# A vision tower on eight cores: zero products first on TensorE, more idle products, the sums of an image in two steps, and new instruction orders

## The chip, the cores and the metric

The kernel runs on the 8 cores of one Trainium2 chip, one program on all of them. The metric is the device time of the slowest core in microseconds (us). Each core does 8 of the 64 images and shares nothing with the others but the memory.

## The reference, cut to what matters

```python
pooled = x.reshape(B, 12, 14, 16, 14, 16).sum(axis=(3, 5))     # x: 64 x 12 x 224 x 224 float32
h = einsum('bcij,ce->bije', pooled, cw).reshape(B, 196, 192)
n = layernorm(h)
q, k, v = split(n @ W_qkv + b_qkv)                             # 192 -> 3 * 192
h = h + softmax(q @ k.T / sqrt(192)) @ v
n = layernorm(h)
h = h + gelu_tanh(n @ W0.T + b0) @ W1.T + b1                   # 192 -> 768 -> 192
```

W0, b0, W1 and b1 are weights times small mixes of nine coefficients. Since each token is a linear map of 12 pooled channels, the kernel works with 12 pooled sums per token and small matrices folded from the weights, and only the hidden layer has its full width of 768.

## The kernel before, in words

**The work.** A core loads its 8 images as 24 tiles `xs` of 128 x 1568 floats (six for each pair of images: for each of three kinds of tile, two halves). VectorE sums the pixels of a patch row (`reduce(g, part)`, 48 instructions on line 511), and TensorE finishes the pooling with small products against selection matrices `lanes` (`sum_rows`). An image then goes through a long chain with five engines in it: `copy_p` (ScalarE), `norm1` (VectorE), `root1` and `scale_p` (GpSimd), `turn_phat` (TensorE), `copy_phat` (ScalarE), `scores` (TensorE), `maxima` (VectorE), `exponentials` (ScalarE), `turn_probs`, `copy_probs`, `weigh`, `context` (VectorE), `turn_u`, `copy_u`, `apply_g2`, `norm2` (VectorE), `root2` and `scale_u` (GpSimd), `turn_uhat`, `copy_uhat`. Tokens then pass the hidden layer in five feeds, `FEEDS = ((0,1),(2,3),(4,5),(6,),(7,))`: for each of six blocks of 128 hidden units `hidden(f, t)`, `gelu(f, t)`, a high part and a low part of the result (`high_part`, `low_part`: GpSimd for the first ten of thirty units, VectorE for the others), and five products `project_hi`, `project_lo`. At the end of a feed `take_low` and `take_out` (ScalarE) and `join_out` (VectorE) bring the result to `out_a` and `out_b`, and `send` stores it.

**The setup.** Before the first image can pass `sum_rows`, small matrices are folded from the weights, in turns of TensorE and ScalarE: `turn_cw`, `coefficients0`, `queries_keys`, `token_matrix`, `lane_matrix`, each with a copy on ScalarE behind it. `turn_cw` waits for `cwc` from VectorE, which needs only the tensor `cr` that ScalarE's queue loads.

**The order.** Each engine runs a list written out by hand or by a planner (`SP_ORDER`, `DVE_ORDER`, `PE_ORDER`, `ACT_ORDER`, `POOL_ORDER`); every step waits on semaphores for its inputs, so a step that waits holds all behind it on its engine. SyncE issues all loads and stores in one queue. There are 12 buffers of `xs` (`XBUFS`), so load g waits for the reductions of load g - 12.

**Idle products.** `idle(bank, n)` issues n products of 128 x 128 by 128 x 120 whose result nobody reads; one is two instructions in the trace. They read the identity matrix, which is part of the tensor `cf`, so TensorE begins with a wait for `cf`:

```python
def idle_from():
    pe.wait_ge(cf_landed, 16)
...
def idle(bank, n):
    for _ in range(n):
        mm(ps[:, bank, 512 - IDLE_N:], ident, ident[:, 0:IDLE_N])
...
def idle_into(f, n):
    for _ in range(n):
        mm(ps[:, out_bank(f) + 1, 0:IDLE_N], nothing[:], ident[:, 0:IDLE_N], False, False)
```

Of the kernel before, what the change touches and what calls it, by code (L numbers as in the profile page):

```python
# [31 lines left out]
EMBED = 192  # L32
# [26 lines left out]
U_BY_DVE = frozenset({7})  # L59
HIGH_BY_DVE = frozenset(range(10, 30))  # L60
# [60 lines left out]
FILLS = 18  # L121
# [7 lines left out]
DVE_ORDER = (
    ("centre",), ("reduce", 0, 0), ("reduce", 0, 1), ("reduce", 1, 0), ("reduce", 1, 1), ("reduce", 2, 0),  # L130
    ("reduce", 2, 1), ("reduce", 3, 0), ("reduce", 3, 1), ("norm1", 0), ("reduce", 4, 0), ("reduce", 4, 1),
    ("reduce", 5, 0), ("reduce", 5, 1), ("reduce", 6, 0), ("maxima", 0), ("reduce", 6, 1), ("reduce", 7, 0),
    ("centre_basis",), ("reduce", 7, 1), ("norm1", 1), ("reduce", 8, 0), ("reduce", 8, 1), ("context", 0),
    ("reduce", 9, 0), ("reduce", 9, 1), ("stack_g2",), ("reduce", 10, 0), ("norm1", 2), ("maxima", 1),
    ("reduce", 10, 1), ("norm2", 0), ("reduce", 11, 0), ("reduce", 11, 1), ("context", 1), ("maxima", 2), ("norm1", 3),
    ("reduce", 12, 0), ("reduce", 12, 1), ("norm2", 1), ("reduce", 13, 0), ("stack_f",), ("maxima", 3), ("context", 2),
    ("reduce", 13, 1), ("reduce", 14, 0), ("norm2", 2), ("reduce", 14, 1), ("context", 3), ("reduce", 15, 0),
    ("reduce", 15, 1), ("norm2", 3), ("reduce", 16, 0), ("reduce", 16, 1), ("reduce", 17, 0), ("reduce", 17, 1),
    ("norm1", 4), ("reduce", 18, 0), ("reduce", 18, 1), ("norm1", 5), ("reduce", 19, 0), ("reduce", 19, 1),
    ("join_out", 0), ("reduce", 20, 0), ("reduce", 20, 1), ("reduce", 21, 0), ("maxima", 4), ("reduce", 21, 1),  # L140
    ("reduce", 22, 0), ("norm1", 6), ("reduce", 22, 1), ("reduce", 23, 0), ("reduce", 23, 1), ("maxima", 5),
# [103 lines left out]
def build(nc, x, rows, full, wqkv, wfc, wproj, out):  # L245
    with ExitStack() as ctx:
# [126 lines left out]
        def reduced_by(g):  # L373
            return sum(2 if t in HALVED else 1 for t in range(g + 1))
# [217 lines left out]
        def _(pe):  # L592
# [6 lines left out]
            def idle_from():  # L599
                pe.wait_ge(cf_landed, 16)  # L600
# [531 lines left out]
```

## Time and profile before

| | |
|---|---|
| three runs, device time of the slowest core | 113.29, 113.36, 115.62 us; median 113.36 |
| profiled execution, span of the slowest core (core 7) | 111.6 us |
| spans of the eight cores in it | 109.4 to 111.6 us |
| TensorE busy | 92.1 us, 83% of the span |
| VectorE, ScalarE, GpSimd busy | 77.9, 51.5, 54.1 us |

The span runs from the first to the last instruction of a core in the profiled execution, and no other time of that execution is at hand. The median of the runs is 1.8 us above it, which is what lies around the span. PE is TensorE's products, PEld its weight loads, DVE is VectorE, ACT ScalarE, POOL GpSimd, SP SyncE; a q behind a name is that engine's issuing of DMAs. Line 594 is the helper that issues every product, so products are told apart by their tiles. The ends of products are modelled and overlap; their starts are recorded. So the cost of a group of products is best read as the distance from its start to the start of the next group.

### The profile page before, as it was taken

The page shows a single profiled execution, that of the slowest core. Times are in us where ns is not written, and L with a number is a line of the kernel's source. Part 1 is how long each engine was busy: PE and PEld are TensorE (multiplying, and loading weights), DVE is VectorE, ACT ScalarE, POOL GpSimd, SP SyncE. Part 2 cuts the span into 40 slices and gives each one's busy share as a digit, 9 for nine tenths or more (in the row PEclk, how much of TensorE's full clock was granted, in tenths as well). Part 3 has the DMA queues.
Part 4 walks back from the last instruction along what each step waited for, and adds up shares of the span by engine and source line. Part 5 has one row for each costly group of instructions (what it writes and reads, how often), then busy time and mean ns, then how long its engine had stood idle before and what let it go on. Part 6 is the DMA issues. An engine that isn't in the chain of part 4 may idle for free.

```text
span 111.6 us, 1926 instructions; the slowest of 8 cores (109.4 to 111.6 us)
## 1 busy us (share of the span) xinstructions
PE 92.1 (83%) x654; PEld 83.5 (75%) x654; DVE 77.9 (70%) x185; ACT 51.5 (46%) x129; POOL 54.1 (48%) x127
## 2 busy tenths in 40 slices
PE   0000499989999899989989999689999899999970
PEld 0000499989989896979869989569898699999960
DVE  1144676000591699999999999999977738898841
ACT  4000001020001434346459864898997696548630
POOL 8910000000499228777853999999965651300000
PEclk9999999999999999999999999999999999999999
DMA  3999999999999999999999993030000030000221
GB/s 53 273 243 294 321 324 326 287 248 375 383 305 313 333 342 328 342 329 357 337 337 324 358 328 123 0 108 0 0 6 0 0 108 0 0 9 26 82 57 54
DMA packets 5128, 22.41 MB, mean 201 GB/s; under 512 B 623, under 2 KB 1711, under 8 KB 5118
## 3 DMA queue, kind: packets, MB, share of 16 engines
q1 hardware_dynamic: 5092, 22.19, 61.3%
q8 instruction: 5, 0.08, 0.3%
q10 hardware_dynamic: 26, 0.09, 0.3%
q14 instruction: 5, 0.04, 0.1%
HBM read 21.08 MB, written 1.20 MB: 200 GB/s over the span
## 4 chain that ended last, share of the span: by engine, by line
PE 52%; DVE 17%; POOL 14%; DMA 8%; issue 3%; SPq 2%; ACTq 1%; ACT 0%; POOLq 0%; DVEq 0%
PE ps L594 47%; DVE pooled L511 10%; DMA cf<-full 8%; POOL h_lo L1088 6%; PE ps L737 2%; POOL inv_std L1054 2%; PE ps L754 1%; POOL inv_std L1078 1%; PE ps L772 1%; SPq L431 1%; POOL phat_split L408 1%; DVE g_stack L496 1%; DVE f_stack L502 1%; POOL phat_split L405 1%; SPq L444 1%
## 5 line engine op out<-in xcount | busy, mean ns | idle before, releaser
L511 DVE TENSOR_REDUCE pooled<-xs 128x49 f32<-128x784 f32 x48 | 44.0, 959 | 5.6 <-DMA xs<-x 5.6
L594 PE MATMUL ps<-cf 128*128 128x120 f32 x98 | 19.5, 339 | 12.6 <-DMA cf<-full 12.6
L594 PEld LDWEIGHTS ps<-cf 128*128 128x128 f32 x98 | 16.6, 242 | 13.0 <-DMA cf<-full 12.6
L594 PE MATMUL ps<-h_hi,w_parts 128*128 128x392 f32 (+1 forms) x90 | 23.0, 320 | 0.0
L594 PE MATMUL ps<-h_lo,w_parts 128*64 128x392 f32 (+3 forms) x60 | 17.7, 317 | 0.1
L975 ACT ACTIVATE h_f<-ps 128x392 f32<-128x392 f32 (+1 forms) x30 | 12.9, 438 | 7.6 <-PE ps L594 6.7
L594 PEld LDWEIGHTS ps<-h_hi,w_parts 128*128 128x128 f32 x90 | 15.4, 190 | 0.6
L1069 POOL TENSOR_TENSOR u_split<-p_tok,zero 98x48 fp32r<-98x48 f32 x8 | 2.3, 282 | 26.4 <-ACT p_tok L920 26.4
L1078 POOL TENSOR_TENSOR inv_std<-var,minus_half 98x2 f32<-98x2 f32 x8 | 5.9, 740 | 9.4 <-DVE var L557 9.3
L1088 POOL TENSOR_TENSOR h_lo<-h_f,h_hi 128x392 fp32r<-128x392 f32 x10 | 10.3, 1041 | 0.0
L594 PEld LDWEIGHTS ps<-h_lo,w_parts 128*64 128x64 f32 (+1 forms) x60 | 9.7, 162 | 0.6 <-POOL h_lo L1088 0.4
L594 PE MATMUL ps<-uhat_stack,f_stack 128*128 128x392 f32 (+1 forms) x30 | 9.7, 342 | 0.0
L586 DVE TENSOR_TENSOR h_lo<-h_f,h_hi 128x196 fp32r<-128x196 f32 (+1 forms) x20 | 8.5, 440 | 0.3
L520 DVE TENSOR_TENSOR prod<-p_tok,ps 98x24 f32<-98x24 f32 x8 | 1.4, 172 | 10.2 <-ACT p_tok L920 10.2
L937 ACT ACTIVATE probs<-ps,neg_max 98x196 f32<-98x196 f32 x16 | 5.9, 424 | 2.9 <-DVE neg_max L527 2.9
L594 PEld LDWEIGHTS ps<-lanes,pooled 128*98 128x98 f32 x64 | 7.1, 182 | 0.0
L580 DVE CAST h_hi<-h_f 128x196 fp32r<-128x196 f32 (+1 forms) x20 | 6.0, 304 | 1.5 <-ACT h_f L975 1.3
L594 PE MATMUL ps<-lanes,pooled 128*98 128x38 f32 x64 | 7.1, 261 | 0.0
L527 DVE TENSOR_REDUCE neg_max<-ps 98x2 f32<-98x392 f32 x8 | 4.5, 560 | 3.5 <-PE ps L594 3.5
L1054 POOL TENSOR_TENSOR inv_std<-var,minus_half 98x2 f32<-98x2 f32 x8 | 5.6, 700 | 2.6 <-DVE var L523 2.6
L853 ACT COPY cwt<-ps 96x64 f32<-96x64 f32 x1 | 0.2, 208 | 13.9 <-PE ps L594 13.9
L594 PE MATMUL ps<-phat_tok,probs_t 98*98 98x14 f32 x64 | 6.6, 233 | 0.0
(129 smaller groups left out, 180.2 us busy)
## 6 DMA issues: line engine op xcount, KB each, us to landing
xs<-x SPq DMA_DIRECT2D x24, 784.0 KB, 20.1
out<-out_a SPq DMA_DIRECT2D x3, 196.0 KB, 1.9
w0t<-wfc SPq DMA_DIRECT2D x1, 576.0 KB, 19.2
w_f<-wproj SPq DMA_DIRECT2D x1, 576.0 KB, 22.8
wqkv_sb<-wqkv SPq DMA_DIRECT2D x1, 432.0 KB, 8.3
out<-out_b SPq DMA_DIRECT2D x3, 98.0 KB, 2.1
out<-out_a SPq DMA_DIRECT2D x2, 98.0 KB, 1.7
out<-out_b SPq DMA_DIRECT2D x2, 49.0 KB, 2.2
```

What stands on the lines that cost most here:

```text
L511: dve.tensor_reduce(pooled[:, g, at], xs[:, g % XBUFS, at], AX.X, ALU.add).then_inc(reduced, 1)
L527: dve.tensor_reduce(neg_max[:, i % SLOTS], ps[0:HALF, i % SLOTS, 0:2 * TOKENS].rearrange("p (h k) -> p h k", h=2), AX.X, ALU.max, negate=T ...
L580: dve.tensor_copy(h_hi[:, slot, at], h_f32[:, slot, at]).then_inc(late_h_hi, 1)
L586: dve.tensor_tensor(h_lo[:, slot, at], h_f32[:, slot, at], h_hi[:, slot, at].bitcast(F32), ALU.subtract).then_inc(late_h_lo, 1)
L594: return pe.matmul(o, a, b, start=start, stop=stop)
L737: last = pe.transpose(ps[:, s, at:at + HALF], parts.bitcast(F32), ident[0:HALF, 0:HALF])
L937: last = act.activation(probs[:, s, h], ps[0:HALF, s, TOKENS * h:TOKENS * (h + 1)], ACT.Exp, bias=neg_max[:, s, h:h + 1])
L975: last = act.activation(h_f32[:, unit % H_BUFS, 0:columns(f)], summed_h, ACT.Gelu_apprx_tanh)
L1054: pool.tensor_tensor(inv_std[:, i % SLOTS, 0], var[:, i % SLOTS, 0], minus_half[:], ALU.pow).then_inc(inv1_ready, 1)
L1069: pool.tensor_tensor(hi, p.unsqueeze(2).broadcast_to(twice), no.unsqueeze(2).broadcast_to(twice), ALU.add).then_inc(p_hi_ready, 1)
L1078: pool.tensor_tensor(inv_std[:, i % SLOTS, 1], var[:, i % SLOTS, 1], minus_half[:], ALU.pow).then_inc(inv2_ready, 1)
L1088: pool.tensor_tensor(h_lo[:, slot, at], h_f32[:, slot, at], h_hi[:, slot, at].bitcast(F32), ALU.subtract).then_inc(h_lo_ready, 1)
```

## The change

- `nothing`, a tile of zeros, grows from 128 x 128 to 128 x 512 and is filled by GpSimd's very first instruction of the step `fill`. `idle_from` is gone. TensorE begins with `warm(4)`, four products of 128 x 128 by 128 x 512 on zeros, which wait for that fill only.
- All idle products read `nothing` on both sides. There are 112 of them where there were 61 (five products that led the list are replaced by `warm`). 49 of the 112 stand ahead of `scores(0)` (18 before), 94 ahead of `hidden(0, 0)` (49 before), 18 behind it (12 before).
- `own_out(1)`, a wait for both halves of a feed's result, is gone; `idle_free(f, n)` is idle products that wait for `out_b` of feed f.
- `sum_rows(i)` becomes `sum_rows(i, 0)` and `sum_rows(i, 1)`, one for each half of an image, each with its own increment of `summed`; `copy_p` waits for both.
- SyncE issues `wqkv` first, then load 0, `full` (which is `cf`), the biases, loads 1 to 6, `wfc`, loads 7 to 11, `wproj`, the others. Before it was load 0, `wqkv`, the biases, load 1, `full`, loads 2 to 5, `wfc`, 6, 7, `wproj`.
- There is code for feeds without high and low parts (`PLAIN`, `project_plain`, `take_b`), but `PLAIN` is empty, so nothing of it is issued; every step of the feeds is as before.
- The orders of all engines are new. The steps in them are the same but for those named above. The number of reductions ahead of some of VectorE's steps, before and after:

| step | before | after | step | before | after |
|---|---|---|---|---|---|
| `norm1(0)` | 8 | 9 | `context(2)` | 27 | 31 |
| `maxima(0)` | 13 | 13 | `context(3)` | 30 | 31 |
| `centre_basis` | 15 | 13 | `norm2(2)` | 29 | 35 |
| `context(0)` | 18 | 17 | `norm2(3)` | 32 | 35 |
| `stack_g2` | 20 | 17 | `norm1(4)` | 36 | 40 |
| `stack_f` | 27 | 21 | `join_out(0)` | 40 | 40 |
| `norm2(1)` | 26 | 27 | `maxima(4)` | 43 | 44 |

The core of the diff:

```diff
-FILLS = 18
+FILLS = 17
 SP_ORDER = (
-    ("load", 0), ("load_wqkv",), ("load_biases",), ("load", 1), ("load_full",), ("load", 2), ("load", 3), ("load", 4),
-    ("load", 5), ("load_wfc",), ("load", 6), ("load", 7), ("load_wproj",),
+    ("load_wqkv",), ("load", 0), ("load_full",), ("load_biases",), ("load", 1), ("load", 2), ("load", 3), ("load", 4),
+    ("load", 5), ("load", 6), ("load_wfc",), ("load", 7), ("load", 8), ("load", 9), ("load", 10), ("load", 11),
+    ("load_wproj",), ...
 PE_ORDER = (
-    ("idle_from",), ("idle", 3, 5), ("turn_cw",), ("idle", 3, 2), ("coefficients0",), ("idle", 3, 4), ("queries_keys",),
-    ("token_matrix",), ("idle", 3, 2), ("lane_matrix",), ("idle", 3, 1), ("sum_rows", 0), ("coefficients1",),
-    ("bases",), ("idle", 3, 2), ("turn_phat", 0), ("idle", 3, 2), ("scores", 0), ...
+    ("warm", 4), ("turn_cw",), ("coefficients0",), ("idle", 3, 10), ("queries_keys",), ("idle", 3, 14),
+    ("token_matrix",), ("idle", 3, 1), ("lane_matrix",), ("idle", 3, 10), ("sum_rows", 0, 0), ("sum_rows", 0, 1),
+    ("idle", 3, 10), ("coefficients1",), ("bases",), ("turn_phat", 0), ("idle", 3, 4), ("scores", 0), ...
 ACT_ORDER = (
...
-    ("gelu", 4, 1), ("gelu", 4, 2), ("take_low", 3), ("gelu", 4, 3), ("take_out", 3), ("gelu", 4, 4), ("gelu", 4, 5),
-    ("take_out", 4), ("take_low", 4),
+    ("gelu", 4, 1), ("gelu", 4, 2), ("gelu", 4, 3), ("gelu", 4, 4), ("gelu", 4, 5), ("take_low", 3), ("take_out", 3),
+    ("take_low", 4), ("take_out", 4),
...
-        nothing = sb("nothing", [128, 128])
+        nothing = sb("nothing", [128, 512])
...
-            def idle_from():
-                pe.wait_ge(cf_landed, 16)
+            def warm(n):
+                pe.wait_ge(blank, 1)
+                for _ in range(n):
+                    mm(ps[:, 3], nothing[:, 0:128], nothing[:])
...
-                    mm(ps[:, bank, 512 - IDLE_N:], ident, ident[:, 0:IDLE_N])
+                    mm(ps[:, bank, 512 - IDLE_N:], nothing[:, 0:128], nothing[:, 0:IDLE_N])
...
+            def idle_free(f, n):
+                pe.wait_ge(*out_b_done(f))
+                for _ in range(n):
+                    mm(ps[:, out_bank(f) + 1, 512 - IDLE_N:], nothing[:, 0:128], nothing[:, 0:IDLE_N])
-            def sum_rows(i):
+            def sum_rows(i, h):
...
-                for h in range(2):
-                    o = ps[0:HALF, s, SUMS * h:SUMS * (h + 1)]
-                    pe.wait_ge(reduced, reduced_by(max(own, shared) + h))
-                    mm(o, pooled[:, own + h], lanes[:, 0], True, False)
-                    last = mm(o, pooled[:, shared + h], lanes[:, 1 + odd], False, True)
-                last.then_inc(summed, 1)
+                o = ps[0:HALF, s, SUMS * h:SUMS * (h + 1)]
+                pe.wait_ge(reduced, reduced_by(max(own, shared) + h))
+                mm(o, pooled[:, own + h], lanes[:, 0], True, False)
+                mm(o, pooled[:, shared + h], lanes[:, 1 + odd], False, True).then_inc(summed, 1)
...
-                act.wait_ge(summed, i + 1)
+                act.wait_ge(summed, 2 * i + 2)
...
             def fill():
+                pool.memset(nothing[:], 0.0).then_inc(blank, 1)
                 pool.memset(phat_tok[:], 0.0).then_inc(filled, 1)
```

## Rows read from the trace of the kernel before

**Rows 1.** The page: busy share of 40 slices of 2.8 us each.

```profile
PE   0000499989999899989989999689999899999970
...
DVE  1144676000591699999999999999977738898841
...
PEclk9999999999999999999999999999999999999999
DMA  3999999999999999999999993030000030000221
```

**Rows 2.** TensorE in order of time, 12 to 38 us: start, length, instructions.

```profile
12.60 2.49 PE L594 MATMUL ps<-cf 128*128 128x120 f32 x10 [12.60 <-DMA cf<-full]
15.01 1.49 PE L594 MATMUL ps<-cr,cwc 12*96 12x32 f32 x8
...
18.32 2.06 PE L594 MATMUL ps<-cf 128*128 128x120 f32 x8
20.17 2.66 PE L594 MATMUL ps<-cwt,wqkv_sb 96*96 96x32 f32 x16
23.18 0.38 PE L594 MATMUL ps<-qkt 96*12 96x1 f32 x8 [0.35 <-ACT qkt L863]
...
27.37 1.43 PE L594 MATMUL ps<-lanes,pooled 128*98 128x38 f32 x8
28.74 2.72 PE L594 MATMUL ps<-mix_in,cr 9*128 9x4 f32 x12
...
33.05 1.65 PE L594 MATMUL ps<-wqkv_sb,cwt_ctx 96*128 96x192 f32 x4
...
37.02 1.29 PE L594 MATMUL ps<-cf 128*128 128x120 f32 x10
```

**Rows 3.** VectorE in order of time, 5 to 41 us, with the wait ahead.

```profile
5.59 0.35 DVE L474 SCALAR_TENSOR_TENSOR cwc<-cw_mean,cr 12x192 f32<-12x192 f32 x1
...
14.64 1.84 DVE L511 TENSOR_REDUCE pooled<-xs 128x49 f32<-128x784 f32 x2 [0.52 <-DMA xs<-x]
...
29.16 0.18 DVE L520 TENSOR_TENSOR prod<-p_tok,ps 98x24 f32<-98x24 f32 x1 [9.86 <-ACT p_tok L920]
...
37.22 0.57 DVE L527 TENSOR_REDUCE neg_max<-ps 98x2 f32<-98x392 f32 x1 [3.29 <-PE ps L594]
...
39.45 0.34 DVE L486 TENSOR_REDUCE basis_mean<-ps 32x1 f32<-32x192 f32 x1
...
40.42 0.95 DVE L511 TENSOR_REDUCE pooled<-xs 128x49 f32<-128x784 f32 x1
```

**Rows 4.** The same ten instructions on core 0, then on core 5.

```profile
36.05 2.38 PE L594 MATMUL ps<-cf 128*128 128x120 f32 x10
```
```profile
36.01 1.29 PE L594 MATMUL ps<-cf 128*128 128x120 f32 x10
```

**Rows 5.** Busy time by stretch: PE, PEld, DVE, ACT, POOL, granted clock, DMA.

```profile
37.00:59.30 22.30, 21.12 (x178) 18.33 (x178) 21.61 (x47) 10.54 (x28) 13.33 (x35) 1.00 0.99 340
...
80.10:108.10 28.00, 27.42 (x220) 25.21 (x218) 21.93 (x79) 18.95 (x48) 8.85 (x21) 1.00 0.10 29
```

**Rows 6.** Busy time of VectorE by stretch, granted clock, DMA share, GB/s.

```profile
66.00:69.00 3.00, 2.97 (x6) 1.00 0.53 211
```

**Rows 7.** The last reductions on VectorE, then TensorE's first hidden products.

```profile
77.37 2.71 DVE L511 TENSOR_REDUCE pooled<-xs 128x49 f32<-128x784 f32 x3
```
```profile
59.30 0.60 PE L594 MATMUL ps<-uhat_stack,f_stack 128*128 128x392 f32 x2
...
67.98 0.43 PE L594 MATMUL ps<-uhat_stack,f_stack 128*128 128x392 f32 x1
```

**Rows 8.** All engines, the last microseconds.

```profile
107.75 0.28 PE L594 MATMUL ps<-h_lo,w_parts 128*128 128x196 f32 x1
108.06 0.43 ACT L985 ACTIVATE out_a<-ps,b_proj 128x196 f32<-128x196 f32 x1 [1.48 <-PE ps L594]
108.51 0.32 ACT L993 COPY out_b_low<-ps 64x196 f32<-64x196 f32 x1
...
108.87 0.41 DVE L566 SCALAR_TENSOR_TENSOR out_b<-ps,b_proj,out_b_low 64x196 f32<-64x196 f32 x1 [1.42 <-ACT out_b_low L993]
```

More of the change, by code:

```diff
@@ L59 @@
 U_BY_DVE = frozenset({7})
+PLAIN = frozenset()
+PLAIN_UNITS = frozenset(HT * f + t for f in PLAIN for t in range(HT))
+SPLIT_UNITS = tuple(u for u in range(HT * 5) if u not in PLAIN_UNITS)
 HIGH_BY_DVE = frozenset(range(10, 30))
@@ L135 @@
[L135 to L139, printed above, removed]
@@ L150 @@
[L150 to L152 removed]
+    ("reduce", 2, 1), ("reduce", 3, 0), ("reduce", 3, 1), ("reduce", 4, 0), ("norm1", 0), ("reduce", 4, 1),
+    ("reduce", 5, 0), ("reduce", 5, 1), ("reduce", 6, 0), ("centre_basis",), ("maxima", 0), ("reduce", 6, 1),
+    ("reduce", 7, 0), ("norm1", 1), ("reduce", 7, 1), ("reduce", 8, 0), ("stack_g2",), ("context", 0),
@@ new lines @@
+    ("idle", 3, 1), ("sum_rows", 2, 1), ("idle", 3, 2), ("idle", 7, 2), ("idle", 3, 2), ("turn_probs", 1),
+    ("idle", 3, 1), ("apply_g2", 0), ("idle", 7, 1), ("weigh", 1), ("idle", 3, 1), ("turn_phat", 2), ("idle", 3, 3),
+    ("idle", 7, 2), ("scores", 2), ("sum_rows", 3, 0), ("sum_rows", 3, 1), ("idle", 7, 1), ("turn_u", 1),
+    ("idle", 7, 1), ("turn_probs", 2), ("idle", 7, 4), ("add_resid", 0), ("idle_into", 0, 1), ("turn_phat", 3),
+    ("idle_into", 0, 1), ("apply_g2", 1), ("idle_into", 0, 2), ("scores", 3), ("weigh", 2), ("idle_into", 0, 2),
@@ new lines @@
+    ("project_lo", 0, 1), ("project_lo", 0, 2), ("project_lo", 0, 3), ("turn_uhat", 2), ("turn_uhat", 3),
+    ("sum_rows", 5, 1), ("project_hi", 0, 5), ("hidden", 1, 0), ("project_hi", 0, 4), ("project_lo", 0, 4),
+    ("project_lo", 0, 5), ("hidden", 1, 1), ("hidden", 1, 2), ("idle_free", 0, 2), ("hidden", 1, 3),
+    ("idle_free", 0, 1), ("add_resid", 1), ("idle_into", 1, 3), ("turn_phat", 4), ("idle_into", 1, 1),
+    ("turn_phat", 5), ("project_hi", 1, 2), ("scores", 4), ("project_hi", 1, 0), ("sum_rows", 6, 0),
@@ L371, in nth, with nth_split, splits_before @@
             return sum((j in late) == (i in late) for j in range(i + 1))
+        def nth_split(unit, late):
+            return sum((j in late) == (unit in late) for j in SPLIT_UNITS if j <= unit)
+        def splits_before(f):
+            return sum(g not in PLAIN for g in range(f))
         def reduced_by(g):
```

205 lines of the change are left out of this document (113 added, 92 removed).

## The prediction, made before the changed kernel ran

> **What bounds the kernel now.** I read the page's slices first [rows 1]. DMA is full from the second slice to about 67 us, VectorE is full from 38 us to 80 us but has three empty slices between 20 and 28 us, and TensorE looks full from 12.6 us on. A full TensorE says little here, since idle products count as busy. So I followed VectorE, whose list ties the 48 reductions to the chain of the images. Its idle time in the first 38 us has two large pieces: 9.86 us until `norm1(0)` gets `p_tok`, and 3.29 us until `maxima(0)` gets its scores [rows 3]. Both are waits for TensorE. From `maxima(0)` at 37.22 us VectorE runs almost without a gap (21.61 of 22.30 us in the next stretch [rows 5]) to the end of the last reduction, 77.37 + 2.71 = 80.08 us [rows 7]. The transfers are done well ahead of it: in the stretch from 66 to 69 us DMA is busy for 0.53 of 3 us, so the stream ends near 67.6 us [rows 6]. VectorE is 12.5 us behind the input, and 13.15 us of waits made that lag. From 80.08 us to TensorE's last product at 107.75 + 0.28 = 108.03 us the chains of images 4 to 7 and four images' hidden layer take 27.95 us, with TensorE busy for 27.42 of 28 us [rows 5, 8].
>
> TensorE's setup is what VectorE waits for. It starts at 12.60 us, when `cf` lands, though `cwc` was ready at 5.94 us [rows 2, 3]. And it is slow: ten idle instructions take 15.01 - 12.60 = 2.41 us at its start, eight take 20.17 - 18.32 = 1.85 us, while ten of the same form fill 1.29 us at 37.02 us [rows 2]. That is 0.24 us each against 0.13. The clock column says 1.00 throughout [rows 1], but the rows of cores 0 and 5 show what happens: the same ten instructions, started within 0.04 us of each other, take 2.38 us on one and 1.29 us on the other [rows 4]. I read this as the lower level (1.2 GHz) up to about 36 to 38 us and the higher (2.4 GHz) after it, with no record in the column before the rise. What TensorE did before it rose: from 33.05 us on products of 192, 120 and 98 columns; ahead of that it was just as continuously busy, mostly with 4 to 38 columns, and stayed low [rows 2].
>
> Here a rule meets a row. The Trainium skill, "TensorE: Matmul & The Clock Gate", Part 1, says that the throttled clock is the default and that sustained matmul activity releases it. The row at 18.32 us still shows the slow pace behind nearly 6 us of unbroken issue, so here it was not enough that products followed each other. By the plain rule most of the setup would already have been fast, and zero products would bring little beyond their earlier start; by the rows it was slow to its end, and half of its time is there to be won.
>
> **The change part by part.**
>
> 1. The start. `nothing` is filled first; the nearest fill, `phat_tok` with as many columns, takes half a microsecond, so `warm` begins near 1.3 us. One idle product of 120 columns takes 2 x 0.24 us at the lower level; scaled by columns, four of 512 are at most 4 x 0.48 x 512 / 120 = 8.2 us there, and half that if the clock rose at once. I take the end at 7.0 us (bounds 5.9, when `cwc` is ready, and 9.5). What stood ahead of the rise in the trace were wide products, as those of `warm` are, so I expect the rise in it or just behind it.
>
> 2. The setup at the higher level. From `turn_cw` to `scores(0)` the products that do work fill 37.02 - 15.01 = 22.0 us less the idle ones (13 of them at 0.48 = 6.2 us), so 15.8 us at the lower level, 7.9 at the higher. The new list puts 49 idle products between: 49 x 0.26 = 12.7 us. With 7.0 that is 27.6 us, and four hand-overs to ScalarE that the idle products don't cover may add 0.3 us. So `maxima(0)` starts near 28.0 us instead of 37.22. Inputs are not late for it: `sum_rows(0, ...)` falls near 20.5 us, and load 2 is reduced by 14.64 + 1.84 = 16.5 us [rows 3], with the same bytes ahead of it in the new queue. `wqkv` now goes first, the biases fourth with less ahead of them than `cf` had at 12.6 us; I put them at 9 to 10 us and `queries_keys` at 10.6. If they land later, `queries_keys` waits, and the 14 idle products and everything behind move with it.
>
> 3. VectorE after that. The same work as before between `maxima(0)` and the last reduction, less `centre_basis` (40.42 - 39.45 = 0.97 us [rows 3]), which is now ahead of it: 80.08 - 37.22 - 0.97 = 41.9 us, so 69.9 us. The stream sets the other bound: 67.6 us and two reductions of 0.92 give 69.4 us. These two meet, so what lies early on VectorE may wait for loads 7 to 9 for a while; I take 70.5 us for the end of the last reduction, 9.6 us earlier than before. The bounds are 69.4 and 73.
>
> 4. The hidden layer. `hidden(0, 0)` follows `norm2(1)` and `weigh(3)`; one more reduction is ahead and `centre_basis` is behind it no more, so it moves from 59.30 us to about 50 us. `hidden(1, 0)` moves less: `norm2(3)` has 35 reductions ahead and not 32, 3 x 0.92 = 2.8 us, so from 67.98 [rows 7] to about 61.5 us. Feed 1 thus has some 3 us less lead over the last reduction. The stretch behind has room for a part of that; I charge 1.0 us (bounds 0 and 3). The new wait of `idle_free(0, ...)` for `join_out(0)` holds `hidden(1, 3)`, `add_resid(1)` and `turn_phat(4)` behind it; `add_resid(1)` waited for the same in the old list, so I charge nothing, and 1 us if VectorE is late with it.
>
> 5. Six more idle products behind `hidden(0, 0)`: 6 x 0.26 = 1.6 us if none falls into a wait. Most stand where a result is awaited: 0 taken, 1.6 as the bound. The split of `sum_rows` adds eight increments and no product; it costs nothing and frees TensorE from waiting with a half in hand. Reading zeros on both sides leaves size and form as they are.
>
> 6. The end. `take_low(4)` now goes ahead of `take_out(4)`; on the path to the last store it was 108.51 - 108.06 = 0.45 us behind it [rows 8]. That is 0.4 us off.
>
> Sum: 70.5 + 27.95 + 1.0 = 99.5 us for the last product; the old tail, 111.6 - 108.03 = 3.6 us, less 0.4, gives a span of 102.7 us. The profiled execution's span was 111.6 us and the median of the runs 113.36, 1.76 us above it. So 104.4 us, 9 us or 8% less.
>
> **The rivals.**
>
> A. The clock rises in `warm`, but falls again in the sparse parts of the setup (12 rows, 1 to 38 columns), or rises late. For it: it was low through 20 us of mostly narrow products [rows 2]. Against it: once high, the trace shows no stretch at the lower pitch among equally narrow products between 37 and 59 us, where idle ones stood between. A lapse over the setup's middle third, 7 us at the higher pace, costs 7 us at most; with a shorter one I put the case at 3 to 5 us, 107.4 to 109.4. The Trainium skill's same page says that an idle stretch brings the lower clock back, which by itself fits this case; no row of before shows a fall.
>
> B. Slower than before: zero products do not lift the clock, nor do the idle ones on zeros behind them. Then the setup is 1.3 + 8.2 + 15.8 + 49 x 0.48 = 48.8 us, and `maxima(0)` comes at 49 instead of 37.2 us, 11.6 us late; with the rest moved likewise, 125 us. The point from which it decides: of the 39.3 us of low-level work behind `warm` half is given back from the moment of the rise, so it is slower than before if that moment lies behind about 25 us. Against it: idle products of this form were among those ahead of the rise in the trace; for it: those read the identity, and no row shows products with zeros on both sides.
>
> C. The lag is made up again: VectorE meets the stream, waits in its fixed order for loads and for ScalarE, and feed 1 with its later `norm2(3)` pushes the tail. This takes 3 and the 3 us bounds of points 3 and 4: 2.5 + 2.0 = 4.5 us, 108.9 at the end, 106.5 to 109 as the case.
>
> D. The tail shrinks too, as the new order puts `norm2(5)` and thus feed 2 ahead: at most 2 us, and with the earliest ends of 3 and 4 about 101.
>
> **How the numbers follow.** Forecast case (102.5 to 106.5): 0.50. A: 0.14. B: 0.04. C: 0.18. D (100.5 to 102.5): 0.12. What remains, 0.02, is for a gain eaten up entirely, at about the old time. The range 101 to 109 holds the forecast case, most of A, C and D, and leaves out about 2 in 10. A change of 2% (2.3 us) is about what a measurement here can tell from none: faster 0.92, same 0.03, slower 0.05.
>
> **What would show it.** Right: idle instructions at 0.13 us each from about 8 us on; `sum_rows(0)` near 20 us; `maxima(0)` near 28 us; the last reduction near 70.5 us; the first hidden product near 50 us. The wait of 9.86 us at `norm1(0)` shrinks to a few tenths. Wrong: a pitch of 0.24 anywhere after 9 us (A, B); `queries_keys` waiting for the biases; VectorE waits for `xs` after 30 us beyond 2 us in sum, or more than 30 us from the last reduction to the last product (C).

## The result, and the profile after

The forecast was 104.4 us with a range of 101 to 109. The median of six runs of the changed kernel is 113.81 us (111.55 to 115.50), that of before beside it 113.75; the ratio is 0.984, with a 95% interval of 0.980 to 0.989. The plain medians lie closer together than the ratio says: a ratio here is of the faster runs of both kernels, and none is given where too few of them were left. Three of the six runs of the changed kernel took 115.3 to 115.5 us. In each of these, one or two cores alone took 113.5 to 113.7 us, at a mean granted clock of 0.925, and the shortest core took 106.4 to 107.0 us; no trace of such a run of this kernel is at hand. So in its better half the change gains 1.6% where 8% was forecast, in the median of all runs it gains nothing, and the time lies outside the range. The prediction had given 0.02 to a gain eaten up entirely.

The profiled execution took 111.55 us, its span was 109.8. Its page, the slices of TensorE, VectorE, granted clock and DMA, which answers to [rows 1]:

```profile
PE   5999999999399999979989987999969999999960
...
DVE  1126478392876989996999994989894739798870
...
PEclk9999999999967999999999999999999999999999
DMA  1999999999999999999999997400000030002112
```

TensorE works from the first slice on, VectorE's three empty slices between 20 and 28 us are gone, and there is a notch in the clock row at 30 to 35 us. The cores are now unlike each other, where before they lay within 2.2 us at a clock of 0.99 to 1.00:

```profile
core 0: 106.4 us, clock 0.998
...
core 3: 108.3 us, clock 0.977
...
core 5: 109.8 us, clock 0.982
```

Cores 1, 2, 4, 6 and 7 lie between 106.5 and 108.0. I read core 0 first, on which the clock held. TensorE in order of time, which answers to [rows 2] and to the first hidden products and the last product of [rows 7, 8]:

```profile
1.32 6.48 PE L619 MATMUL ps<-nothing 128*128 128x512 f32 x8 [1.32 <-POOL nothing L1051]
7.73 0.86 PE L619 MATMUL ps<-cr,cwc 12*96 12x32 f32 x8
...
8.85 2.49 PE L619 MATMUL ps<-nothing 128*128 128x120 f32 x20
11.18 1.47 PE L619 MATMUL ps<-cwt,wqkv_sb 96*96 96x32 f32 x16
...
20.15 0.80 PE L619 MATMUL ps<-lanes,pooled 128*98 128x38 f32 x8
...
52.27 0.43 PE L619 MATMUL ps<-uhat_stack,f_stack 128*128 128x392 f32 x1
...
61.99 0.43 PE L619 MATMUL ps<-uhat_stack,f_stack 128*128 128x392 f32 x1
...
102.56 0.27 PE L619 MATMUL ps<-h_lo,w_parts 128*128 128x196 f32 x1
```

Its VectorE, which answers to [rows 3, 7]: `norm1(0)`, `maxima(0)`, `join_out(0)`, one `u_split` behind the last reduction, and the last reduction itself.

```profile
21.30 0.18 DVE L545 TENSOR_TENSOR prod<-p_tok,ps 98x24 f32<-98x24 f32 x1 [1.52 <-ACT p_tok L961]
...
27.94 0.57 DVE L552 TENSOR_REDUCE neg_max<-ps 98x2 f32<-98x392 f32 x1
...
64.30 0.62 DVE L591 SCALAR_TENSOR_TENSOR out_b<-ps,b_proj,out_b_low 64x392 f32<-64x392 f32 x1 [1.39 <-ACT out_b_low L1043]
...
71.37 1.84 DVE L536 TENSOR_REDUCE pooled<-xs 128x49 f32<-128x784 f32 x2
...
75.92 1.26 DVE L572 TENSOR_TENSOR u_split<-u_tok,u_split 98x24 fp32r<-98x24 f32 x1
```

On core 0 the setup came nearly as forecast: idle products at 0.12 us, `sum_rows(0)` at 20.15, `maxima(0)` at 27.94. Behind it things part. The last reduction ends at 73.21, so from `maxima(0)` it is 45.3 us where the forecast had 42.5. From there to the last product, 102.83, it is 29.6 us, where before it was 27.95 and the forecast 28.95.

Core 5, the slowest, loses more in two places. First VectorE, at load 6 and behind it, then TensorE, then the same window on core 0 and on core 5 (its length, busy PE, PEld, DVE, ACT, POOL, granted clock, DMA share, GB/s):

```profile
27.79 0.97 DVE L536 TENSOR_REDUCE pooled<-xs 128x49 f32<-128x784 f32 x1 [2.48 <-DMA xs<-x]
...
29.64 0.55 DVE L552 TENSOR_REDUCE neg_max<-ps 98x2 f32<-98x392 f32 x1
```
```profile
29.85 0.25 PE L707 MATMUL ps<-cf,basis_c 32*96 32x32 f32 x2 [1.68 <-DVE basis_c L515]
...
32.57 1.86 PE L619 MATMUL ps<-nothing 128*128 128x120 f32 x8
```
```profile
30.00:35.00 5.00, 5.00 (x35) 3.88 (x33) 4.68 (x12) 1.14 (x5) 3.08 (x11) 1.00 0.99 337
```
```profile
30.00:35.00 5.00, 5.00 (x35) 4.97 (x34) 4.05 (x7) 1.70 (x5) 4.53 (x7) 0.66 1.04 377
```

The reduction of load 6 stands ahead of `centre_basis` and `maxima(0)` in VectorE's list, and the load is late by 2.5 us. TensorE waits 1.68 us for `basis_c`, and then the granted clock is at the lower of its two levels (1.2 GHz) for a while: eight idle instructions take 1.86 us where core 0 has eight in 1.07. Cores 3 and 7 fell earlier and without a wait, at 25 to 28 us, where TensorE had just issued 16 instructions of 4 and 1 columns. This is core 3: the length of the window, busy TensorE, clock, DMA share and GB/s.

```profile
24.00:30.00 6.00, 6.00 (x38) 0.72 1.01 307
```

On core 5 the last reduction ends at 74.72 + 1.83 = 76.55 us. The miss of 109.8 - 102.7 = 7.1 us on the slowest core is thus made of 1.6 at `maxima(0)`, 4.4 from there to the last reduction (2.8 of them as on core 0; of the other 1.6, by VectorE's waits, 0.9 are for ScalarE's `g_hi` behind TensorE's slow stretch and 0.7 for one more late load), 0.7 in the tail, and 0.4 at the end. This accounts for the fastest of the six runs. The median is 2.3 us above it.

### The profile page after: what moved, and what is told of

Read it like the earlier page. It is cut to its first block, busy times and chain, and to the rows that moved or that the text cites. A ratio compares the mean times of both kernels' runs of the same rounds, so it can differ in the third digit from the quotient of the medians.

```text
span 109.8 us, 2145 instructions; the slowest of 8 cores (106.4 to 109.8 us)
## 1 busy us (share of the span) xinstructions
PE 99.9 (91%) x764; PEld 89.4 (81%) x764; DVE 79.4 (72%) x185; ACT 50.2 (46%) x129; POOL 54.4 (50%) x127
## 4 chain that ended last, share of the span: by engine, by line
PE 46%; DMA 20%; DVE 12%; POOL 6%; SPq 4%; ACT 4%; issue 4%; ACTq 0%; DVEq 0%
PE ps L619 39%; DMA xs<-x 20%; POOL h_lo L1138 4%; DVE pooled L536 3%; SPq L456 3%; PE ps L782 3%; DVE u_split L572 2%; PE ps L765 2%; DVE neg_max L552 1%; PE ps L817 1%; ACT probs L978 1%; POOL inv_std L1128 1%; PE ps L800 1%; ACT h_f L1017 1%; DVE f_stack L527 1%
## 5 line engine op out<-in xcount | busy, mean ns | idle before, releaser
L619 PE MATMUL ps<-nothing 128*128 128x120 f32 (+1 forms) x232 | 40.8, 313 | 2.1 <-POOL nothing L1051 1.3
L619 PEld LDWEIGHTS ps<-nothing 128*128 128x128 f32 x232 | 32.2, 202 | 5.8 <-issue 3.1
L619 PEld LDWEIGHTS ps<-uhat_stack,f_stack 128*128 128x128 f32 x30 | 5.5, 190 | 1.4 <-ACT h_hi L1019 0.9
L619 PEld LDWEIGHTS ps<-phat_tok,probs_t 98*98 98x98 f32 x64 | 6.3, 167 | 0.2
L968 ACT CAST phat_rows<-ps 128x392 fp32r<-128x392 f32 x8 | 3.9, 489 | 4.2 <-PE ps L765 4.1
L1083 POOL TENSOR_TENSOR w0t<-w0t,coef 97x1536 f32<-97x1536 f32 x1 | 2.8, 2765 | 5.6 <-issue 5.6
## 6 DMA issues: line engine op xcount, KB each, us to landing
w_f<-wproj SPq DMA_DIRECT2D x1, 576.0 KB, 28.2
```

The source lines that it names most:

```text
L619: return pe.matmul(o, a, b, start=start, stop=stop)
L968: act.copy(phat_rows[:, i % SLOTS].rearrange("p b n -> p (b n)"), ps[:, i % SLOTS, PHAT_AT:PHAT_AT + 2 * TOKENS]).then_inc(phat_rows_ready, 1)
```

## The experiments

All were timed against before. "Start" means that TensorE begins on zeros instead of waiting for `cf`.

**1. The start and `warm` alone, the old lists behind.**

```
-    ("idle_from",), ("idle", 3, 5), ("turn_cw",), ...
+    ("warm", 4), ("turn_cw",), ...
-                    mm(..., ident, ident[:, 0:IDLE_N])
+                    mm(..., nothing[:, 0:128], nothing[:, 0:IDLE_N])
```

> The kernel before with one part of the change: zero products first, all idle products on zeros, no wait for cf at the head; every list as before but for that head (13 idle products between turn_cw and the first scores and not 49). Theory W (warm lifts the clock and the early start and the pitch carry the gain): the clock rises by 8 us, the first maxima come near 25 us or as early as load 4 and basis allow, so 26 to 29 us against 36 to 37, and the last reduction near 71 us. Rival L (sparse setup lets the clock fall again, which the 36 further idle products are there for): the clock column shows a stretch at 0.5 between 10 and 25 us on most cores, and the first maxima come at 29 to 33 us.

Measured: 111.4 us, ratio 0.983 (0.979 to 0.987). One edit out of many does all that the whole change does. `maxima(0)` starts at 27.5 to 30.1 us on the cores, although the clock had gone back to its lower level behind `warm`. This is core 1, whose last product ends at 98.21 us (span 101.8):

```profile
12.00:27.00 15.00, 13.44 (x71) 12.45 (x69) 9.39 (x12) 1.87 (x10) 4.96 (x9) 0.52 0.99 321
27.00:32.00 5.00, 5.00 (x37) 4.85 (x36) 4.39 (x10) 1.36 (x5) 3.04 (x6) 0.72 1.02 354
32.00:60.00 28.00, 27.49 (x222) 24.71 (x223) 27.32 (x60) 16.80 (x42) 22.05 (x48) 1.00 1.00 335
```

So half of my reason for the gain, the setup at the higher clock, isn't needed for it. Cores 0 and 5 took 109.2 and 109.9 us, with a second low stretch from 41 us on; cores 2 and 4 had one too and took 106.4 and 106.3 us.

**2. The new setup with the old lists, a miss of my own making.**

> The changed kernel's head (warm, 49 idle products, its load order) up to the first scores, and behind it the lists of before on all engines, sums of an image split but back to back. Theory O (the new lists behind the setup lose what the setup gains, by waits of VectorE and by feed 1 being later): from the first maxima to the last reduction 42 to 43.5 us instead of 45.3 on core 0, and from there to the last product 28 us instead of 29.6, so undisturbed cores have spans of 102 to 104 us. Rival S (once VectorE has met the input stream, any list gives the lag back): 44 to 46 us and spans of 106 us or more.

Measured: 118.4 us, 1.045 (1.041 to 1.049). I had kept the new queue of transfers, in which `wproj` comes behind load 11, with GpSimd's old order, which wants it before image 1. On core 0 GpSimd waits for it, and VectorE behind that:

```profile
41.22 2.12 POOL L1094 TENSOR_TENSOR w_f<-w_f,coef 128x1152 f32<-128x1152 f32 x1 [9.89 <-DMA w_f<-wproj]
```
```profile
48.54 0.18 DVE L542 TENSOR_TENSOR prod<-p_tok,ps 98x24 f32<-98x24 f32 x1 [10.44 <-ACT p_tok L963]
```

It tells nothing of the lists; it tells what an order that is only half moved costs.

**3. The changed kernel without `warm`.**

```
-    ("warm", 4), ("turn_cw",), ...
+    ("warm", 0), ("turn_cw",), ...
```

> The changed kernel without the four zero products at the head, all else the same, so TensorE begins with turn_cw near 6 us and the first idle products behind it. Theory W (warm is what lifts the clock early): the clock rises only in or behind the idle products of the setup, 12 to 16 us, and the first maxima come 2 to 4 us later than with warm. Rival (any of the idle blocks does it as well): the rise falls near 10 us, the first maxima stay within 1 us of 28, and the time within 0.5 us of the changed kernel's.

Measured: 114.84 us (110.39 to 115.15), no ratio. The clock rose at 11.0 to 13.1 us on seven cores, where with `warm` it rose at 4.3 to 7.4. On the five cores without a fall behind it, `maxima(0)` came at 28.05 to 28.9 us and the span was 106.6 to 108.0 us; with `warm`, such cores have 27.85 to 28.95 and 106.4 to 108.0 us. On them `warm` buys nothing. The three others took 112.2 to 113.3 us. Cores 0 and 7 were low again from 26 to 37 us, and on core 3 the clock rose at 20.8 us only and `maxima(0)` came at 34.84. So with 49 idle products in it, the setup does depend on the clock; with the 13 of the old list (kernel 11) it doesn't. Three of the four runs took 114.8 us or more, three of six with `warm`; whether `warm` makes such runs rarer stays open.

**4. `centre_basis` and `maxima(0)` ahead of load 6.**

```
-    ("reduce", 6, 0), ("centre_basis",), ("maxima", 0),
+    ("centre_basis",), ("maxima", 0), ("reduce", 6, 0),
```

> The changed kernel with centre_basis and the first maxima ahead of the reduction (6, 0) on VectorE, so neither waits behind load 6. Theory B (TensorE's idle 1.7 us ahead of turn_basis comes from that load, and the clock's fall on core 5 followed it): the wait ahead of turn_basis shrinks below 0.6 us, the first maxima come at 28 us on every core, and fewer cores show a fall of the clock after 27 us; the slowest core gains 1 to 3 us. Rival (the falls come from the narrow products of the setup): cores still fall near 25 to 31 us as often, and the spans move by less than 0.5 us.

Measured: 111.64 us, 0.984 (0.981 to 0.988). `maxima(0)` is at 28.1 to 28.2 us on all eight cores: the step was repaired. The time was not: four cores had a low stretch from 27 to 34 us, their VectorE waited 2.1 us more than that of the others up to the last reduction, and they took 109.2 to 110.0 us. Two more were low from 25 to 28 us and lost next to nothing by it. These and the two without a fall took 106.9 to 107.2 us, so the cost of the lists stays.

**5. The new opening, all old lists behind it, the old queue too.**

> The changed kernel's head (warm, 49 idle products up to the first scores) with the lists of before behind it on all engines, and this time its load order too. Theory O (the new lists behind the setup cost VectorE waits and a longer tail): 42 to 43.5 us from the first maxima to the last reduction on cores whose clock holds, 27.9 us from there to the last product against 29.6, and spans of 102 to 103 us on them. Rival S (once VectorE is ahead, the lag is given back whatever the list): 45 us or more. The clock falls on some cores behind 36 us, where sum_rows(2) waits for its reductions with TensorE idle, as it did with warm alone.

Measured: 110.92 us, 0.975 (0.964 to 0.986). Core 3 comes out as the change was forecast to: 102.4 us against 102.7. Its `maxima(0)`, its last reduction and its last product:

```profile
28.16 0.57 DVE L549 TENSOR_REDUCE neg_max<-ps 98x2 f32<-98x392 f32 x1 [1.12 <-PE ps L616]
...
68.28 2.71 DVE L533 TENSOR_REDUCE pooled<-xs 128x49 f32<-128x784 f32 x3
```
```profile
98.56 0.28 PE L616 MATMUL ps<-h_lo,w_parts 128*128 128x196 f32 x1
```

From 28.16 to 70.99 it is 42.8 us and then 27.85 to the end, as before the change ([rows 3, 7, 8]: 42.86 and 27.95). With the new lists the same stretches are 45.3 and 29.6. The new lists cost 4.2 us behind `maxima(0)`, although `centre_basis`, 1 us of work, has moved ahead of it. The other seven cores took 106.5 to 109.7 us with a low stretch that began at 41 to 43 us and lasted 3.4 or 6.8 us, with a wait of TensorE of 2.7 to 3.5 us for `sum_rows(2, 1)` there.

**6 and 7. Idle products on the identity, not on zeros,** in kernel 1 and in the changed kernel.

> The kernel with warm alone and the lists of before, its idle products read the identity again from behind token_matrix on (cf has landed by then), as those of before did. Theory Z (products on zeros count less for the clock than those on data): the clock falls on fewer cores than with zeros, mean granted clocks of 0.95 and more against 0.87 to 0.93. Rival N (what is multiplied does not matter, TensorE's idle time does): clocks of 0.87 to 0.93 as before, falls at the same places, time within 0.5 us of the run with zeros.

> The changed kernel with its idle products on the identity from behind queries_keys on; size, number and place unchanged. Theory Z: no core falls near 25 or 31 us, all spans 106.4 to 107.5 us, time near 108.5 us. Rival N: cores at a mean clock of 0.96 with spans of 109 to 110 us and some at 0.925 with 113.6 us as often as with zeros.

Measured: 111.95 us, 0.983 (0.976 to 0.991), and 111.7 us, 0.981 (0.970 to 0.991), with the low stretches where they were. Whether the idle products multiply zeros or the identity made no difference.

**8 to 10. Moving TensorE's work about.** Kernel 8 takes `sum_rows(2, *)` behind `scores(1)` in kernel 5; kernel 9 spreads kernel 4's idle products among its narrow products and puts seven instead of three ahead of `turn_basis`; kernel 10 is kernel 5 with both, with `maxima(0)` ahead of load 6 and `context(0)` one reduction later.

```
-    ("sum_rows", 2, 0), ("sum_rows", 2, 1), ("turn_u", 0), ("idle", 3, 1), ("scores", 1), ...
+    ("turn_u", 0), ("idle", 3, 1), ("scores", 1), ("idle", 3, 1), ("sum_rows", 2, 0), ("idle", 3, 1), ("sum_rows", 2, 1), ...
```

> The kernel of the new head and old lists, with sum_rows(2, 0) and sum_rows(2, 1) behind the scores of image 1 with one idle product ahead of each, where they stood ahead of turn_u(0). Theory I (TensorE's wait of some 3 us at sum_rows(2) lets the clock fall near 41 us): the wait is gone, no core falls between 38 and 48 us, and the slowest core gains 3 to 5 us over the version without it. Rival: the falls come elsewhere in that stretch and stay.

> The version with centre_basis and the first maxima early, and the setup's idle products moved to where the clock was seen to fall: the ten ahead of coefficients1 become four ahead of it, four between it and bases and two behind; ahead of turn_basis stand seven where three stood behind it. Theory F (the falls at 25 to 31 us follow the stretch of coefficients1, bases and the wait for basis_c, in which TensorE streams little): no core falls between 20 and 35 us, all spans 106.3 to 107.5 us, time near 108.5 us with no run above 110. Rival (the falls do not hang on that stretch): mean clocks of 0.96 and spans of 109 us on several cores as before.

> The new head with its idle products spread in the same way, the lists of before behind it with small moves: wfc behind load 6, the first maxima ahead of reduction (6, 0), context(0) one reduction later, three idle products ahead of each half of sum_rows(2). If the clock holds: last reduction at 70.5 to 71.5 us, tail 27.9 us, spans of 102 to 103 us on all cores and a time of 104 to 105 us, which is what was forecast for the change. If the earlier lists leave TensorE waiting elsewhere: falls between 38 and 50 us, slowest core 107 to 110 us.

Measured: 112.6 us, 115.2 us (113.4 to 115.5), both without a ratio, and 112.24 us with 0.986 (0.979 to 0.992). None helped; the low stretches went elsewhere. In kernel 9, core 3 fell a second time, in the tail, behind a wait for `u_split`, with which it needs 32.8 us from the last reduction to the last product instead of 29.6:

```profile
79.11 0.52 PE L800 MATMUL ps<-cf,u_split 98*128 98x98 f32 x2 [0.94 <-DVE u_split L572]
```
```profile
80.00:86.00 6.00, 6.00 (x33) 5.96 (x32) 2.07 (x8) 2.53 (x7) 1.18 (x3) 0.50 0.01 3
```

All three treat the fall where it shows. What TensorE waits for ahead of it was still to be found.

**11. The start alone,** kernel 1 with `("warm", 0)`.

> The kernel before with idle products on zeros and no wait for cf at its head, but without the four zero products: only the earlier start, all lists as before. Theory W (the clock carries the gain in the setup): TensorE starts near 6 us and stays at the lower level up to 28 us or later, the first maxima come at 30 to 32 us. Rival D (in the setup the input stream is the bound, the clock matters little there): the first maxima come at 27.5 to 30 us as with warm, and the time is within 1 us of the version with warm, 111.4 us.

Measured: 111.38 us, 0.968 (0.961 to 0.976). TensorE begins at 5.13 us instead of 12.60, at the lower pace until 28 to 30 us (`queries_keys` takes 2.66 us), and still `maxima(0)` comes at 27.90 on core 5. There VectorE has waited 2.71 us for load 6 just before: the input sets this point. And here the cores showed what stood ahead of the falls. Core 0, with VectorE, then GpSimd, then TensorE, then the windows:

```profile
35.47 2.91 DVE L547 TENSOR_TENSOR u_split<-u_tok,u_split 98x24 fp32r<-98x24 f32 x1
```
```profile
35.58 2.76 POOL L1051 TENSOR_TENSOR w_parts<-w_f,w_parts 128x768 fp32r<-128x768 f32 x2
```
```profile
40.18 0.88 PE L594 MATMUL ps<-lanes,pooled 128*98 128x38 f32 x4 [2.65 <-DVE pooled L511]
```
```profile
41.00:46.00 5.00, 5.00 (x27) 5.00 (x27) 4.13 (x9) 1.26 (x4) 3.43 (x10) 0.50 0.96 330
```

And core 5, VectorE, GpSimd, and the same window:

```profile
34.78 0.34 DVE L547 TENSOR_TENSOR u_split<-u_tok,u_split 98x24 fp32r<-98x24 f32 x1
```
```profile
35.05 2.77 POOL L1051 TENSOR_TENSOR w_parts<-w_f,w_parts 128x768 fp32r<-128x768 f32 x2
```
```profile
41.00:46.00 5.00, 4.80 (x46) 4.36 (x44) 4.80 (x13) 3.12 (x9) 3.91 (x13) 1.00 0.98 332
```

The same small operation, the last of `context(0)`, takes 0.34 us where it is over when GpSimd's `split_w1` begins, and 2.91 us where the two meet. On the six cores where it took over 2.5 us the clock fell and the span was 107.8 to 108.8 us, on the two others it held and they took 104.0 and 102.6. The held VectorE doesn't always bring the fall: in kernel 1, on cores 6 and 7, `u_split` took 2.91 and 2.61 us, TensorE waited 2.65 and 2.90 us, the clock held, and the spans were 104.9 and 105.0 us. The Trainium skill, "SBUF — State Buffer", "Who interferes with whom", says that a VectorE instruction with two inputs in SBUF contends with a GpSimd instruction that reads SBUF, that the one issued second is blocked, and that a reduction never is. The trace agrees: `u_split`, with both inputs in SBUF, is stretched, and on core 5 two 128x784 reductions beside the same GpSimd work take 0.97 and 0.96 us, as they do without it. In the order it agrees too if GpSimd's instruction ahead of `split_w1` is counted: on core 0 that one ran from 35.30 to 35.61 us, and `u_split` began at 35.47.

**12 to 14. `split_w1` in twelve pieces,** in kernels 11, 1 and 5.

```
-                    pool.tensor_tensor(w1_parts[:, :, low_at:low_at + n], ...)
+                    for t in range(HT):
+                        pool.tensor_tensor(w1_parts[:, t, low_at:low_at + n], ...)
```

> The early start without wide zero products (e11_start_alone), and GpSimd's split_w1 cut from two instructions of 768 and 384 columns (1.81 and 0.99 us) into twelve of 128 and 64 columns. Theory (VectorE is held by GpSimd): in e11_start_alone VectorE's last operation of context(0) (u_split, 98x24) took 2.5 to 3.0 us on six cores, where it met split_w1, and those six cores are 107.8 to 108.8 us long; on cores 1 and 5 it took 0.22 and 0.34 us, and they are 104.0 and 102.6 us long. If the stretched operation makes TensorE wait about 2.7 us at sum_rows(2) and that wait lowers the clock until about 47 us, then with short pieces u_split takes at most 0.6 us on every core, no TensorE wait over 1 us stands at sum_rows(2), the granted clock stays at the upper level behind 31 us, all cores are 102 to 104.5 us long and the time is 104.5 to 106.5 us. Rival (the clock falls there for another reason, or the pieces hold VectorE as long as the whole did): most cores stay at 107 to 109 us and the time at 110 to 111.5 us.

> The kernel before with warm and the zero idles (e1_warm_only) and split_w1 in twelve pieces. Theory (held VectorE): as in e12_start_alone_chopped the falls at 40 to 48 us go; what stays is the fall at 11 to 14 us behind warm, which the input stream covers, so the cores are 102 to 104.5 us long and the time is 104.5 to 106.5 us, the same as without warm. Rival (warm leaves something behind that lowers the clock later): falls at 40 us stay on some cores and the time is 109 us or more.

> The new opening of TensorE's list with warm and all its idles, the old lists behind it (e5_new_head_old_lists), and split_w1 in twelve pieces. Theory (held VectorE): in e5_new_head_old_lists seven cores had u_split at 2.4 to 3.0 us and lengths of 106.5 to 109.7 us, core 3 had it at 0.22 us and a length of 102.4 us; now all cores come out like core 3, 102 to 104 us, and the time is 104.5 to 106.5 us. Rival (the wait at sum_rows(2) has another cause): u_split is short, TensorE still waits about 3 us at sum_rows(2,1), and the time stays at 110 to 111 us.

Measured: 111.44 us with 0.980 (0.976 to 0.985), 110.35 us without a ratio, and 111.82 us with 0.983 (0.976 to 0.989). Short pieces didn't free VectorE. Core 4 of kernel 12:

```profile
35.78 4.05 DVE L547 TENSOR_TENSOR u_split<-u_tok,u_split 98x24 fp32r<-98x24 f32 x1
```
```profile
35.60 4.18 POOL L1052 TENSOR_TENSOR w_parts<-w_f,w_parts 128x128 fp32r<-128x128 f32 x12
```

Here VectorE stood for the whole series, and the series was longer, 4.18 us instead of 2.76. On the five other cores of kernel 12 where the two met, `u_split` took 2.60 to 2.76 us and ended with the sixth of the twelve pieces, the last of 128 columns. The Trainium skill's section named above says that the blocked engine waits for the whole instruction of the other; by that it would have waited for a piece of 0.45 us. Here the measurement decides: it waited for six, or for all twelve. The cure was wrong, and it left open whether the theory was.

**15. The changed kernel with the old orders from about 60 us on.**

> The changed kernel up to about 60 us, and from there the orders of the kernel before: TensorE from turn_phat(4) on, VectorE from norm1(4) on, ScalarE from behind copy_p(5) on, GpSimd from low_part(0,4) on. Theory (the new order of the later part costs what the forecast missed): the stretch from the last reduction to the last product goes back from 29.6 to 27.9 us, VectorE's wait of 1.4 us for out_b_low ahead of join_out(0) goes, so the stretch from maxima(0) to the last reduction is 43.5 to 44.2 us on a core whose clock holds, and such a core is 102.8 to 104 us long instead of 106.4. Falls of the clock before 35 us stay, so the time of the slowest core is 107.5 to 109.5 us. Rival (the tail is longer because of the earlier part, for instance the work that image 3 and chunk 1 leave over): the tail stays at 29 us or more and the cores at 106 us.

Measured: 111.9 us (111.6 to 117.1), no ratio, cores 107.5 to 109.8. The tail is 27.7 to 27.9 us again, and the wait for `out_b_low` is gone. But the seam made a new wait, 3.3 us for `p_tok` on core 1, and all cores had a low stretch of 3.4 us that began at 68 to 71 us, so nothing is won:

```profile
62.30 0.18 DVE L544 TENSOR_TENSOR prod<-p_tok,ps 98x24 f32<-98x24 f32 x1 [3.27 <-ACT p_tok L965]
```

The 1.7 us of the tail thus come from the order of that part. That they don't come from what is late ahead of it is shown by kernel 3 as well: on its core 0 VectorE waited 2.5 us more before the last reduction than on an undisturbed core, and the tail was 29.6 us all the same. Within the tail the traces show this: by their records, TensorE issues 227 instructions there on core 0 of the changed kernel, where before it issued 217, six more of idle products and four more of `turn_phat`, and it waits 0.95 us where it waited 0.50. It waits for the `u_split` at 75.92 us shown above, which takes 1.26 us instead of 0.18 beside this `low_part` on GpSimd:

```profile
76.12 1.01 POOL L1138 TENSOR_TENSOR h_lo<-h_f,h_hi 128x392 fp32r<-128x392 f32 x1
```

So the changed kernel has the collision of kernel 11 too, at another place. No run removed it there.

**16 to 18. `split_w1` kept off `context(0)`,** in kernels 11, 5 and 1. One line:

```
                 pool.wait_ge(w1_hi_ready, 1)
+                pool.wait_ge(u_split_ready, 1)
```

> The early start without wide zero products (e11_start_alone), and GpSimd's split_w1 waits for the end of VectorE's context(0), the operation that it stretched. Cutting split_w1 into twelve pieces had not freed VectorE (u_split still 2.6 to 4.0 us on six cores), so here the two are kept apart in time; behind context(0) VectorE has two reductions of 0.95 us, then stack_g2, which may be held up to 0.9 us. Theory (the stretch of VectorE causes TensorE's wait at sum_rows(2) and the fall of the clock behind it): u_split at most 0.5 us on every core, TensorE's wait at sum_rows(2) at most 1.5 us, no fall between 38 and 48 us, cores 102.3 to 105 us long, time 104.5 to 106.8 us. Rival (the falls come without that wait): u_split is short, the clock falls at 38 to 48 us all the same, cores 106 to 109 us and the time 109.5 to 111.5 us.

> The new opening of TensorE's list with warm and its idles, the old lists behind it (e5_new_head_old_lists), and split_w1 waiting for context(0). Theory (held VectorE): u_split at most 0.5 us, no wait of 2 to 4 us at sum_rows(2,1), cores 102.3 to 105 us long, time 104.5 to 106.8 us, the same as e16_start_alone_split_later within 1 us, so that warm and the wider idles buy nothing. Rival: waits of 2 to 4 us and falls at 38 to 48 us stay, 110 to 112 us.

> The kernel before with warm and the zero idles (e1_warm_only) and split_w1 waiting for context(0). Theory (held VectorE): the second falls at 40 to 49 us go, the clock stays low only from 11 to 30 us, cores 101.8 to 105 us long, time 104.5 to 106.8 us. Rival (the low stretch behind warm itself brings the later fall): falls at 40 to 49 us stay on some cores, 109.5 us or more.

Measured: kernel 16 took 107.2 us, ratio 0.940 (0.934 to 0.946); kernel 18 took 108.29 us, 0.945 (0.936 to 0.953); kernel 17 took 110.17 us (107.95 to 111.69), no ratio. Kernel 16 is the fastest of all and beats both kernels of the study. Its shortest and its longest core, and of the longest VectorE, GpSimd, and two windows:

```profile
core 4: 102.7 us, clock 1.000
...
core 6: 104.7 us, clock 1.000
```
```profile
36.86 0.18 DVE L547 TENSOR_TENSOR u_split<-u_tok,u_split 98x24 fp32r<-98x24 f32 x1
```
```profile
37.19 2.78 POOL L1052 TENSOR_TENSOR w_parts<-w_f,w_parts 128x768 fp32r<-128x768 f32 x2 [0.28 <-DVE u_split L547]
```
```profile
38.00:41.00 3.00, 2.31 (x23) 2.19 (x23) 2.23 (x6) 0.91 (x3) 1.97 (x2) 1.00 0.99 341
41.00:46.00 5.00, 4.21 (x39) 3.68 (x39) 4.77 (x14) 2.78 (x7) 3.97 (x12) 1.00 0.98 327
```

GpSimd starts 0.3 us later, `u_split` takes 0.18 us, TensorE's wait at `sum_rows(2)` is 0.7 us instead of 2.65, and the clock holds. In the one profiled execution of each, of the eight cores of kernel 16 one fell, core 1 from 43.9 to 47.3 us without a wait of TensorE of 0.9 us or more ahead, and of kernel 18 also one, core 6 from 44.3 to 47.7 us; in kernels 11 and 1 it was six and four. So the theory held for most cores, and the times, 107.2 and 108.3 us, came out above the 104.5 to 106.8 expected. In kernel 17, which adds the new opening, `u_split` is short on every core too. Still cores 0, 6 and 7 show clocks of 0.85, 0.68 and 0.59 between 42 and 50 us, on core 0 behind a wait of 1.63 us at `sum_rows(2, 1)`, with 107.7 us on the slowest. So the held VectorE is the cause of most of the falls at 40 us in kernels 1 and 11, not of all, and why the new opening does worse than the bare start stays open.

## Why the prediction was wrong

**Points 1 and 2** came nearly as forecast on core 0: `sum_rows(0)` at 20.15 (20.5 forecast), `maxima(0)` at 27.94 (28.0). `warm` ended at 7.8, not 7.0, and `norm1(0)` still waited 1.52 us, not a few tenths. But the reason was wrong by half, and that the number came out so close was in part luck. Kernel 11 has no wide zero products and runs its setup at the lower pace, and its `maxima(0)` is as early: load 6 decides that point, and TensorE needed only to start before the `cf` transfer landed. I had checked the inputs for `sum_rows(0)` and not for the reductions that VectorE's list puts ahead of `maxima(0)`. On core 5 this cost 1.6 us.

**Point 3** is the step that failed. I took VectorE's stretch to be the same work as before, 41.9 us behind `maxima(0)`, and gave 0.6 us for meeting the stream. That is true of the old lists (42.8 us with `centre_basis`, core 3 of kernel 5). With the new ones it is 45.3 us on a core whose clock held: VectorE's waits rise from 0.2 to 3.4 us, 1.4 of them for ScalarE's `out_b_low` at `join_out(0)`, 0.2 for ScalarE's `g_hi`, 1.8 for TensorE. None of them is for a load, so the 0.6 us for meeting the stream weren't needed. The diff redrew all five lists, and I priced only the operations that had moved past `maxima(0)`.

**Point 4** charged 1.0 us for the tail; it was 1.7. `hidden(0, 0)` at 52.3 and `hidden(1, 0)` at 62.0 were put at 50 and 61.5. The cost lies in the order behind 60 us (kernels 15 and 3), not in feed 1's lead as I had argued.

**Point 5:** the six more idle products were taken at nothing. Three of them, six instructions, stand in the tail, where TensorE has hardly a gap; they weren't measured by themselves. **Point 6** gave 0.4 us at the end and got nothing: from the last product to the span's end it is 109.8 - 106.18 = 3.6 us, as before. ScalarE and SyncE's queue on core 0:

```profile
102.96 0.32 ACT L1043 COPY out_b_low<-ps 64x196 f32<-64x196 f32 x1 [0.61 <-PE ps L619]
...
103.30 0.42 ACT L1027 ACTIVATE out_a<-ps,b_proj 128x196 f32<-128x196 f32 x1
...
103.75 0.33 SPq L478 DMA_DIRECT2D out<-out_a  x1
...
104.13 0.47 SPq L481 DMA_DIRECT2D out<-out_b  x1
```

The copy does go first and `out_b` is done earlier, but the queue sends `out_a` ahead of it, which is now the late one. The last send comes 104.13 - 102.83 = 1.30 us behind the last product; before it was 1.28.

**The rivals.** C in part, the lag given back by waits in fixed orders and by the tail, is what happened on every core: 2.8 + 0.7 = 3.5 us beyond the forecast on core 0, where it had 4.5. But its two signs didn't show: there is no wait for `xs` behind 30 us on core 0, and the tail is 29.6 us, not over 30. The waits were for ScalarE and TensorE. A, a fall of the clock, came on top on single cores, at 25 to 35 us, later than I had put it. I had treated the two as alternatives, each with its own chance; they added up, and on core 5 and in kernels 9 and 11 a wait for VectorE stood ahead of the fall. On cores 3 and 7 none did, and why they fell stays open. And with eight cores the time is that of the slowest, so a fall that meets three cores of eight, as here, is in nearly every run. A range that ended at 109 had room for one of them. B did not occur. D was wrong in sign.

## What to carry to other kernels

Ask of a wait that you remove what the other inputs of that point are, and price a redrawn order by its waits, not by the operations in it: on cores without a fall at 40 us, keeping the old lists behind the early start ended 4 us earlier than the new ones (102.4 against 106.4). Where cores that run the same program differ by some per cent, compare a good and a bad core of one run in order of time; the first instruction whose length differs is the lead. Where VectorE has small two-input operations, tie a GpSimd instruction of some microseconds behind them by a semaphore, and ahead of a run of reductions: here that one line took the ratio from 0.968 to 0.940.

## What the runs showed of the hardware that I had not expected

- A 98x24 VectorE operation with two SBUF inputs, 0.18 us by itself, took 2.9 us beside two GpSimd operations of together 2.76 us, and beside twelve of together 4.18 it took 2.60 to 2.76 us on five cores and 4.05 on one: it got in behind the sixth or behind the last, not behind the one under way.
- TensorE's clock came back down with and without a wait ahead. In kernel 1 it was granted 0.52 from 12 to 27 us with TensorE busy for 13.44 of 15 us, mostly in narrow products; on core 3 of the changed kernel it fell within 6 us of unbroken work; in kernel 11 it was granted 0.50 from 41 to 46 us behind a wait of 2.65 us. In kernel 1 it held behind the same wait on core 6.
- Zero products lift the clock: in the changed kernel it rose at 4.3 to 7.4 us, when TensorE had issued nothing but `warm`. Idle products on zeros and on the identity held it alike (kernels 6 and 7: 0.983 and 0.981, against 0.983 and 0.984 on zeros).
